# A graph network layer: the scalar engine also fetches one gather tile in 24 supertiles by single rows

### What does this kernel compute?

```
for l in range(3):
    hx = h @ W_node[l]
    ef = relu(edge_attr @ W_e1[l] + b_e1[l]) @ W_e2[l] + b_e2[l]
    att_in = concatenate([hx[dst], hx[src], edge_attr], axis=-1)
    a = sigmoid(relu(att_in @ Wa1[l] + ba1[l]) @ Wa2[l] + ba2[l])
    msg = a * (hx[src] + ef)
    out = segment_sum(msg, dst, num_segments=n) + bias[l]
    out = layer_norm(out, ln_g[l], ln_b[l])
    if l < 2: out = relu(out)
    h = out + h
```

### What was edited?

In the supertile at place 22 of each 24 (26 of them per layer, 78 in all) GpSimd gathers four tiles in place of five. ScalarE fetches the 128 rows of the fifth by single DMAs into a new buffer `act_staged`, six rows behind each of its supertiles at places 0 to 20 and two at place 21; SyncE copies the buffer into the slot. All loops of supertiles now go over 24 in place of 12, so that the places are known when the program is built. ScalarE's loads of window bases skip their runtime bounds check. ScalarE also waits for the table of offsets before the first layer and for the new table's writes at the start of each layer.

```diff
+SP_TILES = (11, 23)
+ACT_TILE = 22
+ACT_ROWS = 6
...
+        def tiles_of(q):
+            return TILES - 1 if q in SP_TILES or q == ACT_TILE else TILES
...
-            with eng.Fori(1, LATEST) as g:
-                for r in range(TURN):
-                    rounds(g, r, False)
...
+            with eng.Fori(0, LATEST // 2) as m:
+                two_strides(m, False)
...
# SyncE
+                def hand_over_act(m):
+                    sp.wait_ge(s_act_one, (l * HALVES + m + 1) * (16 * P))
+                    mark(sp)
+                    sp.wait_ge(s_sc, freed(l, m * PERIOD + ACT_TILE, SLOTS))
+                    mark(sp)
+                    sp.dma_start(msg[ACT_TILE % SLOTS][:, TILES - 1, 0:2 * C], act_staged[:, :]).then_inc(s_act_tile, 16)
...
                         for n in range(STRIDE):
+                            if n == 2 and u == 0 and not (isinstance(g, int) and g == 0):
+                                hand_over_act(m - 1)
...
# GpSimd
-                with pool.Fori(0, PERIODS) as g:
-                    for n in range(STRIDE):
-                        step(g * STRIDE + n, n % SLOTS, TILES - 1 if n == STRIDE - 1 else TILES)
+                with pool.Fori(0, HALVES) as m:
+                    for q in range(PERIOD):
+                        step(m * PERIOD + q, q % SLOTS, tiles_of(q))
...
# ScalarE
+            act.wait_ge(s_rofd, 16)
...
                         min_val=0, max_val=N - 1,
+                        skip_runtime_bounds_check_because="a base is the smallest destination of a supertile or the first node of its window")
...
+                def single_rows(i, s, k):
+                    if isinstance(s, int) and s == S - 1:
+                        return
+                    m, r = turn
+                    q = r * SLOTS + k
+                    if q == 0:
+                        act.wait_ge(s_act_at, (l * (HALVES + 1) + m) * 16 + 16)
+                        mark(act)
+                        act.wait_ge(s_act_tile, (l * HALVES + m) * 16 + 16)
+                        mark(act)
+                    at = q * ACT_ROWS
+                    if at < P:
+                        _, offs = nc.values_load_multi_w_load_instructions(
+                            act_row_at[0:1, at:min(at + ACT_ROWS, P)], engines=[mybir.EngineType.Activation], min_val=0,
+                            max_val=(2 * NPAD - 1) * ROW_BYTES,
+                            skip_runtime_bounds_check_because="the sources are nodes, as in the indices of the gathers")
+                        for j, off in enumerate(offs):
+                            act.dma_start(act_staged[at + j:at + j + 1, :].bitcast(U8),
+                                          bytes_[:, bass.ds(off, ROW_BYTES)]).then_inc(s_act_one, 16)
+                    if q == ACT_TILE:
+                        row_offsets(m + 1)
...
-                supertiles(act, [(0, take_r), (0, next_pair), (1, attention), (0, indices)],
+                supertiles(act, [(0, take_r), (0, next_pair), (1, attention), (0, indices), (0, single_rows)],
...
# VectorE, z_sum
+                    if q == ACT_TILE:
+                        dve.wait_ge(s_act_tile, (l * HALVES + m) * 16 + 32)
```

More of the change, by code:

```diff
@@ L72, in gnn_kernel @@
     TURN = STRIDE // SLOTS
+    PERIOD = 2 * STRIDE
+    HALVES = PERIODS // 2
+    ACT_AT = PERIODS + 1
+    ROW_TILES = PERIODS + 1 + HALVES + 1
     T = E // P
@@ L84, in gnn_kernel @@
     assert GROUPS % 2 == 0 and BLOCKS % LB == 0 and ROUNDS * SLOTS % STRIDE == 0 and N + LATE < 1 << 15
-    assert PERIODS == LATEST + LOOPED and LATEST > 1 and PERIODS % 2 == 0 and len(LOADS_OF_STEP) == STRIDE and ROW_BYTES == 8 * C
+    assert PERIODS == LATEST + LOOPED and LATEST > 1 and PERIODS % 2 == 0 and LATEST % 2 == 1 and LOOPED % 2 == 1 and len(LOADS_OF_STEP) == STRIDE and ROW_BYTES == 8 * C
     assert REST > 0 and WIN == 1 << WIN_BITS
@@ L116, in gnn_kernel @@
         number_d = dram("supertile_numbers", [NUMBERS, S])
-        row_d = dram("single_row_offsets", [2, PERIODS + 1, P], I32)
+        row_d = dram("single_row_offsets", [2, ROW_TILES, P], I32)
         acc = sb("acc", [P, ACC])
@@ L162, in gnn_kernel @@
         row_at = sb("row_at", [1, 2, P], I32)
-        row_src = sb("row_src", [PERIODS + 1, P], I32)
-        row_off = sb("row_off", [PERIODS + 1, 2, P], I32)
+        act_staged = sb("act_staged", [P, 2 * C])
+        act_row_at = sb("act_row_at", [1, P], I32)
+        row_src = sb("row_src", [ROW_TILES, P], I32)
+        row_off = sb("row_off", [ROW_TILES, 2, P], I32)
         half_byte = sb("half_byte", [P, 2])
@@ L276, in gnn_kernel @@
         s_tile = sem("single_row_tile_landed")
+        s_act_at = sem("scalar_row_offsets_landed")
+        s_act_one = sem("scalar_single_rows_landed")
+        s_act_tile = sem("scalar_single_row_tile_landed")
         s_cur = sem(
@@ L311, in gnn_kernel, with fetched, rounds @@
         turn = []
-        def fetched(l, g, r):
-            own = STRIDE // SLOTS * 16 * TILES - 16
-            return l * (PERIODS * own) + g * own + (r + 1) * (16 * TILES) - (16 if r == TURN - 1 else 0)
+        def tiles_of(q):
+            return TILES - 1 if q in SP_TILES or q == ACT_TILE else TILES
+        def fetched(l, m, q):
+            own = sum(tiles_of(n) for n in range(q % SLOTS, PERIOD, SLOTS)) * 16
+            upto = sum(tiles_of(n) for n in range(q % SLOTS, q + 1, SLOTS)) * 16
+            return l * (HALVES * own) + m * own + upto
         def supertiles(eng, stages, nodes=(), between=None):
             last = S - 1 + max((lag for lag, _ in stages), default=0)
-            def rounds(g, r, first):
+            def rounds(g, m, p, r, first):
                 i = g * TURN + r
@@ L335, in rounds @@
                         back = (k - lag) // SLOTS
-                        turn[:] = (g, r + back) if r + back >= 0 else (g - 1, r + back + TURN)
-                        body(i + (k - lag) // SLOTS, i * SLOTS + (k - lag), (k - lag) % SLOTS)
+                        if r + back >= 0:
+                            turn[:] = (m, p * TURN + r + back)
+                        else:
+                            turn[:] = (m if p else m - 1, (1 - p) * TURN + r + back + TURN)
+                        body(i + back, i * SLOTS + (k - lag), (k - lag) % SLOTS)
                     if first:
@@ L341, in rounds, with two_strides @@
                                 body(g - LATEST, 0, g - LATEST, g * STRIDE - 1)
+            def two_strides(m, first):
+                for p, n in ((1, m), (0, m + 1)):
+                    for r in range(TURN):
+                        rounds(n * 2 + p, n, p, r, first)
             for n in [*range(SLOTS)]:
@@ L347, in supertiles @@
             for r in range(1, TURN):
-                rounds(0, r, False)
-            with eng.Fori(1, LATEST) as g:
-                for r in range(TURN):
-                    rounds(g, r, False)
-            with eng.Fori(LATEST, LATEST + LOOPED - 1) as g:
-                for r in range(TURN):
-                    rounds(g, r, True)
+                rounds(0, 0, 0, r, False)
+            with eng.Fori(0, LATEST // 2) as m:
+                two_strides(m, False)
+            with eng.Fori(LATEST // 2, (LATEST + LOOPED) // 2 - 1) as m:
+                two_strides(m, True)
             for r in range(TURN):
-                rounds(LATEST + LOOPED - 1, r, True)
+                rounds(PERIODS - 1, HALVES - 1, 1, r, True)
             for n in range(ROUNDS * SLOTS, last + 1):
@@ L359, in supertiles @@
                     if n - lag < S:
-                        turn[:] = divmod((n - lag) // SLOTS, TURN)
+                        turn[:] = divmod((n - lag) // SLOTS, 2 * TURN)
                         body((n - lag) // SLOTS, n - lag, (n - lag) % SLOTS)
@@ L510, in _ @@
             sp.dma_start(row_src[PERIODS:PERIODS + 1, :], handed[0:1, :]).then_inc(s_rsrc, 16)
+            handed = src[0:HALVES * PERIOD * EDGES].rearrange("(m q n) -> m q n", m=HALVES, n=EDGES)[:, ACT_TILE, EDGES - P:EDGES]
+            sp.dma_start(row_src[ACT_AT:ACT_AT + HALVES, :], handed).then_inc(s_rsrc, 16)
+            sp.dma_start(row_src[ACT_AT + HALVES:ROW_TILES, :], handed[0:1, :]).then_inc(s_rsrc, 16)
             sp.wait_ge(s_base_w, 32)
@@ L531, in _ @@
             sp.sem_inc(s_tile, 32)
+            sp.sem_inc(s_act_tile, 16)
             with sp.Fori(0, L) as l:
@@ L592, in _ @@
                     strides(m)
+                hand_over_act(HALVES - 1)
                 hand_over(PERIODS // 2 - 1, 1, PERIODS * STRIDE - 1)
@@ L777, in _ @@
             first_indices(0)
-            act.wait_ge(s_rsrc, 32)
+            act.wait_ge(s_rsrc, 64)
             for half in range(2):
-                act.activation(row_off[:, half, :], row_src[:, :], ACT.Identity, bias=half_byte[0:PERIODS + 1, half:half + 1],
+                act.activation(row_off[:, half, :], row_src[:, :], ACT.Identity, bias=half_byte[0:ROW_TILES, half:half + 1],
                                scale=float(ROW_BYTES)).then_inc(s_roff, 1)
```

(29 more changed lines are left out.)

### What did one profiled run look like?

How to read it: one execution, slowest core, us unless ns; L and a number is a source line. 1 busy time by engine, 2 the same in 40 slices (tenths; PEclk the granted TensorE clock), 3 DMA queues, 4 the chain that set the end, 5 groups by cost and what they waited for, 6 DMA issues and landing times.

```text
span 11856.1 us, 209882 instructions
## 1 busy us (share of the span) xinstructions
PE 5922.8 (50%) x29601; PEld 5280.6 (45%) x29602; DVE 4951.2 (42%) x15465; ACT 2357.1 (20%) x6493; POOL 8867.4 (75%) x9306
## 2 busy tenths in 40 slices
PE   4455555555555445555555555544444444444444
PEld 4444444444444444444444444444444444444444
DVE  5344444444444434444444444443444444444444
ACT  2122222222222112222222222221111111111111
POOL 5777777777777677777777777767777777777777
DMA  6233333333333222333333333322233333332332
GB/s 167 80 83 83 83 82 83 83 83 83 83 83 83 78 80 82 83 83 83 83 83 83 83 83 83 83 78 80 82 82 82 82 82 82 82 82 82 82 82 75
DMA packets 842263, 996.50 MB, mean 84 GB/s; under 512 B 484967, under 2 KB 584743, under 8 KB 841254
## 3 DMA queue, kind: packets, MB, share of 16 engines
q0 software_dynamic: 295008, 604.77, 19.4%
q10 hardware_dynamic: 458690, 338.64, 9.8%
q1 hardware_dynamic: 87937, 47.74, 1.5%
HBM read 928.56 MB, written 51.41 MB: 83 GB/s over the span
## 4 chain that ended last, share of the span: by engine, by line
POOL 43%; issue 41%; DMA 7%; PE 3%; DVE 2%; DVEq 1%; POOLq 1%; ACT 1%; ACTq 1%; SPq 0%
POOL msg_all L665 43%; DMA msg_all<-gather_table,idx 7%; PE out_ps L950 2%; DVE ahot L1210 1%; DVEq L1219 0%; ACT idx L772 0%; POOLq L685 0%; DVE hot L1191 0%; DVE logit L1205 0%; SPq L490 0%; DVE zw L1199 0%; POOLq L688 0%; PE zr_ps L930 0%; POOLq L684 0%; ACT a L840 0%
## 5 line engine op out<-in xcount | busy, mean ns | idle before, releaser
L665 POOL DMA_INDIRECT msg_all<-gather_table,idx x9219 | 8790.5, 954 | 2861.8 <-issue 2751.1
L950 PE MATMUL out_ps<-ahot,msg_all 128*128 128x32 f32 x18750 | 4386.3, 403 | 5342.1 <-DVE ahot L1210 5320.6
L950 PEld LDWEIGHTS out_ps<-ahot,msg_all 128*128 128x128 f32 x18750 | 4139.1, 329 | 5834.6 <-DVE ahot L1210 3432.2
L1186 DVE TENSOR_TENSOR z<-zr_ps,msg_all 128x320 f32<-128x320 f32 x1875 | 922.1, 492 | 6011.8 <-DMA msg_all<-gather_table,idx 5994.5
L840 ACT ACTIVATE a<-logit,cur 128x5 f32<-128x5 f32 x1875 | 560.9, 299 | 5465.3 <-DVE logit L1205 3266.8
L943 PE MATMUL zr_ps<-right,left_ring 117*128 117x128 bf16 x9375 | 1335.0, 308 | 441.3 <-DVE left_ring L1175 427.6
L835 ACT ACTIVATE msg_all<-zr_ps 128x320 f32<-128x320 f32 x1875 | 817.1, 436 | 3540.4 <-PE zr_ps L943 3317.8
L943 PEld LDWEIGHTS zr_ps<-right,left_ring 117*128 117x128 bf16 x9375 | 1095.8, 157 | 532.3 <-issue 492.9
L1199 DVE SCALAR_TENSOR_TENSOR zw<-z,cur 128x320 f32<-128x320 f32 x1875 | 910.3, 486 | 0.0
L1205 DVE TENSOR_REDUCE logit<-zw 128x5 f32<-128x320 f32 x1875 | 901.5, 481 | 0.1
L1175 DVE TENSOR_SCALAR left_ring<-rel_ring,pidx 96x640 bf16<-96x640 int16 x1875 | 840.6, 448 | 35.4 <-DMA right<-p_table 22.8
(11 more groups left out here) (118 smaller groups left out, 1275.8 us busy)
## 6 DMA issues: line engine op xcount, KB each, us to landing
staged<-gather_table SPq DMA_DIRECT2D x19968, 0.5 KB
rel_ring<-dst_minus_base ACTq DMA_DIRECT2D x936, 240.0 KB
msg_all<-gather_table,idx POOLq DMA_INDIRECT x9219
right<-p_table ACTq DMA_DIRECT2D x1875, 12.0 KB
left_ring<-attr_parts ACTq DMA_DIRECT2D x936, 22.5 KB
left_ring<-attr_parts ACTq DMA_DIRECT2D x939, 7.5 KB
left_ring<-attr_parts ACTq DMA_DIRECT2D x936, 15.0 KB
gather_table<-tabs ACTq DMA_DIRECT2D x98, 128.0 KB, 1.9
```

The source lines that it names most:

```text
L665: pool.indirect_dma_start(out=msg[k][:, j, 0:2 * C], out_offset=None, in_=table, in_offset=bass.IndirectOffsetOnAxis(ap=idx[:, at, j:j + 1 ...
L950: t = pe.matmul(out_ps[:, par, 0:WIN], msg[k][:, j, C:3 * C], ahot[:, par, j, :], start=(j == 0), stop=(j == TILES - 1))
L1186: dve.tensor_tensor(z[:, :, :], z_part(k % 2), msg[k][:, :, 0:C], ALU.add).then_inc(s_zsum, 1)
```

### How long did it take before?

| | |
|---|---|
| median of 3 runs | 11855.34 us (11855.0 to 11855.98) |
| the profiled execution, its time | 11858.0 us |
| its span in the trace | 11856.1 us |
| GpSimd (POOL) busy | 8867.4 us, 75% |
| TensorE (PE) busy | 5922.8 us, 50% |
| VectorE (DVE) busy | 4951.2 us, 42% |
| ScalarE (ACT) busy | 2357.1 us, 20% |
| DMA engines, mean busy share by slice | two to three tenths after the first slice |
| chain that ended last | POOL 43%, issue 41%, DMA 7%, PE 3%, DVE 2% |

### Did it help?

The edit hardly moved the run time (-0.34%).

| | before | after |
|---|---|---|
| median | 11853.38 us (7 runs, 11849.69 to 11855.98) | 11812.47 us (7 runs, 11809.88 to 11817.31) |
| ratio, with its 95% interval | | 0.9966 (0.9954 to 0.9977) |
| gathers | 9219 | 9141 |
| GpSimd in gathers and in the gaps before them, us | 8790.5 + 2861.8 | 8747.9 + 2858.8 |

The change gains 40.9 us, 0.34%. The forecast was 11770 us: the sign is right, the gain is about half of what was forecast, and the 98 us that the gathers were to give have lost 57 somewhere.

The account below looks back on a forecast made before the run. GpSimd's gathers with their gaps bound the kernel, 11.65 ms of 11.86; 78 left out at 1.254 us give 98 us, less 10 to 15 us of side costs: 11770 us, 0.7% faster, range 11740 to 11880 us.

Parts of the forecast that it names:

- the 98 us that the gathers were to give: On GpSimd: 78 gathers left out, 26 per layer, at 1.254 us each, shorten the whole by 98 us.
- That GpSimd sets the pace and that each gather left out gives 1.254 us: GpSimd's gathers bound the kernel; each one left out saves its full pace, 0.954 us plus a 0.30 us gap.
- That the doubled loops move nothing by themselves: Loops of supertiles over 24 in place of 12: claimed to change the time by nothing on their own.
- That six rows cost ScalarE 2.3 us: ScalarE behind a supertile: six rows at SyncE's 0.376 us a row, register loads included, about 2.3 us.
- That the idle time before ScalarE's relu holds the rows, with some microseconds of lag to spare: ScalarE's 2.2 to 2.4 us idle before relu holds the rows almost exactly; it may lag some microseconds before GpSimd sees it.
- The 10 to 15 us taken off for side costs: Taken off the gain: offsets wait before layer one, layer starts, places where node work and rows meet; 10 to 15 us.
- The way to the other side that the forecast named: ScalarE filled beyond a supertile's 6.3 us sets the pace; 0.1 us too much costs 188 us: 11945 us; slower, chance 0.19.

### Why was the prediction half right?

**The main cause.** The gathers left out are worth what they were said to be, 99.7 us. The change keeps 35 to 41 of that, and the largest part of the loss, 27 to 33 us, comes with the six row DMAs behind each supertile, which fill ScalarE to the edge of what it can take. With the doubled loops alone the kernel took 12.9 us more than before; with the 78 gathers left out of that kernel too, and nothing fetched in their place, 86.9 us less: that makes the 99.7. That ScalarE's time alone can cost as much as was lost is shown by two kernels that fetch no row and only occupy ScalarE behind each supertile: with 2.7 us of it the kernel took 77.9 us less than before, with 3.2 us 249.7 us more. The change's six row DMAs with their load take 3.0 us, between the two; no run occupied ScalarE for just so long without rows. On one chip the change took 42.6 us more than the kernel with 2.7 us of filling. By a run on another chip, about 19 of these go with the rows' bytes and their copy; the other 24 are as much as the change adds in waits of GpSimd.

**That GpSimd sets the pace and that each gather left out gives 1.254 us** held: 1.28 us measured.

**That the doubled loops move nothing by themselves** was wrong, by 12.9 us (1.001, 1.000 to 1.002). In the records of ScalarE the turn of a loop has a stop of 2.65 us (median of 66) between the branch and the next instruction where loops of 12 had 0.2 us; with the loops alone it is 3.30 us, and no wait of GpSimd comes of it. The cost shows in longer gathers: on one chip a gather took 952.9 ns in the kernel before, and 954.2 and 954.3 in two kernels that have the doubled loops and leave ScalarE room, 12 to 13 us over all.

**That six rows cost ScalarE 2.3 us** was the step that failed, since it took SyncE's pace for ScalarE's. SyncE issues 16 rows in 6.01 us and loads eight offsets at a time. On ScalarE the load of six offsets alone takes 942 ns (median), and load and DMAs together about 3.0 us: 0.7 us more behind each of 1,716 supertiles, 1.2 ms over the kernel. At 2.7 us, nearer to the forecast's 2.3, ScalarE absorbs the work: the kernel that only occupied it so long lost about 9 us against the one with the gathers left out and nothing in their place.

**That the idle time before ScalarE's relu holds the rows, with some microseconds of lag to spare** was argued from two supertiles of one pair. It left out that the programs of the engines cross where node work lies. There ScalarE, late, delays a copy that TensorE needs for the node product; TensorE, whose program has that product ahead of a message sum, then starts the sum late, and the sum frees GpSimd's slot. TensorE's wait for this copy went from 53.6 us before to 416.0. GpSimd's gaps beyond the usual 0.3 us are 24 us in the changed kernel against none before.

**The 10 to 15 us taken off for side costs** should have been about 60. As far as the runs part it: 13 us for the loops, about 19 for the rows' bytes and the copy (with one DMA for six rows the kernel took 68.1 us less than before), and the rest, 27 to 33 us, for six DMAs where one would do. That this rest is ScalarE's time is shown as far as it is waits: the kernel with 3.2 us of filling and no rows has them too, and the one with one DMA for six rows has none. That the number of the DMAs, or rows that lie apart in the table, cost nothing of their own is not shown. Seen from GpSimd, the loss is 24 us of waits that the kernel before does not have, and 28 us of longer gathers, 956.0 ns each against 952.9 on the same chip.

**The way to the other side that the forecast named,** ScalarE filled beyond a supertile's time so that it sets the pace, 0.1 us a supertile being worth some 188 us, is near to what was at work, but too wide. With 3.2 us of filling GpSimd waited up to 5.6 us for sums in layers one and two, and at most 0.7 us in layer three, which has no table products. So ScalarE is not too slow in every supertile; it is late where the table products cross it, and what it delays there is TensorE. The change stops just short of that, and 0.2 us more of ScalarE behind a supertile crosses it.

How gathers get longer is in the traces: it depends on what VectorE is doing when a gather starts. In the changed kernel a gather that starts while VectorE runs `zw`, which has two inputs in SBUF, takes 1040 ns on average when `zw` has 0.20 to 0.25 us left, 1144 with 0.30 to 0.35 left and 1238 with 0.40 to 0.45 left. One that starts within `ahot`, with two such inputs as well, takes 1037 with 0.20 to 0.25 left. One that starts within `logit`, a reduction of one input, or within `z`, with one input in PSUM, takes 943 with as much left, and so does a gather that meets none of these. Two inputs are not the whole of it: within `left_ring`, which has one, a gather takes 1044. On one chip the gathers that start with over 0.13 us of `zw` left went from 82 in the kernel before to 369 in the changed one, and what they take beyond 944 ns from 8.5 us to 49.2; for those in `ahot` it fell from 51.8 us to 29.4. So the change shifts VectorE against the gathers. A late ScalarE is only part of that shift: with the doubled loops and one DMA for six rows, on the same chip, 285 gathers started so within `zw`. All this is read from records; no run moved VectorE on purpose.

The Trainium skill, page "SBUF — State Buffer", section "Who interferes with whom", says that a VectorE instruction with two SBUF inputs contends with a GpSimd instruction that reads SBUF, and that `tensor_reduce` does not contend. The trace agrees with both: gathers, which read their indices from SBUF, are held up by `zw` and `ahot` and not by `logit`, which is a `tensor_reduce`.

### What carries over to other kernels?

Price work on the engine that is to do it: the same DMA issue with its offset load cost 0.38 us a row on one queue and 0.50 on the other, and "busy 20%" said nothing about an engine that issues loads in every second step. Before an engine is given work to the brim, sum its whole turn, with node work, branches and register loads, and look for the places where a slower program of its delays an engine that the bottleneck waits for. Where the sum comes close, test it with a block of work that only takes time: two such kernels, 0.5 us a supertile apart, showed a step of 328 us.

### What did the runs show of the hardware that was not expected?

A loop over 24 supertiles makes ScalarE stop at each turn: 2.65 us between the branch and the next instruction (66 turns), where loops of 12 had 0.2 us. The queue that carries instructions grew along with it. Before (queue: packets, MB, share of 16 engines):

```profile
q14 instruction: 602, 4.92, 0.1%
```

after:

```profile
q14 instruction: 1600, 13.11, 0.4%
```

One packet of this queue starts within each of the 66 stops of the changed kernel, three or four in each of the longer stops with the loops alone, and none in a turn of the kernel before. That the stop is a wait for instructions is inferred from this; no run shows it directly.

The same kernel before took 11844.4, 11853.4 to 11853.8 and 11873.6 us beside the different runs, 0.25% apart, as much as many a change is worth: gains of this size are read only against a neighbour on the same chip.
